# Edge attributes of a max convolution as two scaled fp16 parts turned on TensorE, with three-chunk comparisons in the build and tables rounded in four pieces

## What was changed

The attributes are scaled by a power of two, taken from a bound on their absolute values, and split into two fp16 parts; four column blocks hold first part, rest, first part, rest, so that one matmul with 128 rows (weights' first part twice, weights' rest twice) gives the product that two matmuls gave. In the first max convolution TensorE turns them (eight 128 x 128 transposes a unit into one PSUM bank), ScalarE copies them to SBUF and stores them for the second convolution, which loads them with an ordinary DMA. The bound comes from ScalarE, which sums absolute values of attribute chunks during the build. The comparisons with the places in a tile are made for three chunks (one window) instead of six. The node table is rounded in four pieces, and a product's matmuls wait for the piece that they read.

```diff
-PAIR = 2
+PAIR = 1
...
+        attr_banks = [psX[:, b * QUAD:(b + 1) * QUAD].bitcast(F16).rearrange("q (r p) -> q r p", p=P) for b in range(2)]
...
+        CUTS = [(0, 6), (6, 16), (16, 32), (32, NT)]
...
 
+                def load_attr(d, buf, after=True):
+                    if after:
+                        sp.wait_ge(e_summed, d - 1)
+                    sp.dma_start(attr_chunk[buf], attr_chunks_d[bass.ds(d, 1), :, :].rearrange("t p m -> p (t m)")
+                                 ).then_inc(e_at[buf], 16)
...
+                    load_attr(i * 2 + 1, 1)
                     load_windows(i * 2 + 2, 0, i + 1)
+                    load_attr(i * 2 + 2, 0)
                 sp.wait_ge(s_ast[0], 16 * (NT // 2 + 2))
                 sp.wait_ge(s_ast[1], 16 * (NT // 2 + 1))
...
 
-            def load_unit(v, m):
-
-                sp.dma_start_transpose(attr_t[:, m, :].unsqueeze(1), perm_d[bass.ds(v * UNIT, UNIT), :]
-                                       ).then_inc(c_unit[m], 16)
+            def load_unit(v, m, i):
+
+                if i == 1:
+                    sp.dma_start(attr_t[:, m, :], attr_d[bass.ds(v, 1), :, :].rearrange("a q e -> q (a e)")
+                                 ).then_inc(c_unit[m], 16)
                 sp.dma_start(lines[:, m, :, :].rearrange("p k e -> p (k e)"),
...
                 nc.tensor.matmul(psM[:, 0:2], ones[0:1, :], powers[:, :], start=True, stop=True).then_inc(s_peakt, 1)
-                pe.wait_ge(s_rest, 2 * (k + 1))
 
             def product(k):
 
                 spread_scales(k)
+                first_tiles = [t0 for t0, _ in CUTS]
 
                 def tile(i, r, landed):
                     pe.wait_ge(s_at[r], landed)
                     pe.wait_ge(s_dev, i * RING + (NT * k + r + 1))
                     for t in range(NT):
+                        if r == 0 and t in first_tiles:
+                            pe.wait_ge(s_rest, len(CUTS) * k + first_tiles.index(t) + 1)
                         last = nc.tensor.matmul(psF[r % 2][:, 0:PARTS * D], adj[:, r, t, :],
                                                 parts[:, t, :, :].rearrange("p s d -> p (s d)"),
                                                 start=(t == 0), stop=(t == NT - 1))
...
+                        if i == 0:
+                            pe.wait_ge(c_attr, u + 1)
+                        pe.wait_ge(c_unit[m], unit_count(i, k_))
                     cols = slice(h * QUAD, (h + 1) * QUAD)
-                    for part in range(PARTS):
-                        nc.tensor.matmul(bank[0:D, :], edge_w[:, part, :], attr_t[0:3 * DE, m, cols],
-                                         start=(part == 0), stop=False)
+                    nc.tensor.matmul(bank[0:D, :], edge_w[:, 0, :], attr_t[:, m, cols], start=True, stop=False)
                     if h == 0:
...
 
+                def turn_attr(v, v0, m):
+                    split = split_by[phase_of(v0)][0]
+                    pe.wait_ge(c_copied, v + 1)
+                    if v0 >= 2:
+                        pe.wait_ge(c_attr, v - 1)
+                    for r in range(8):
+                        last = nc.tensor.transpose(attr_banks[v0 % 2][:, r, :], split[:, m, r, :], ident_h)
+                    last.then_inc(c_turned, 1)
+
                 def step(u, u0, m, k_, gs, at, n):
                     for h in range(2):
                         messages(u, u0, m, k_, gs[h], h)
                         if u0 >= 1:
                             turn(u * 2 + (h - 2), h)
-
+                        if i == 0 and h == 0:
+                            turn_attr(u + 4, u0 + 4, m)
+
+                if i == 0:
+                    for v in range(4):
+                        turn_attr(v, v, v)
                 all_units(pe, step)
                 turn(2 * UNITS - 2, 0)
                 turn(2 * UNITS - 1, 1)
...
                 act.wait_ge(s_scales, k + 1)
-                for t0, t1 in NODE_HALVES:
+                for t0, t1 in CUTS:
                     nc.scalar.activation(parts[:, t0:t1, 0, :], table[:, t0:t1, :], ACT.Copy, scale=scales[:, 0:1]
                                          ).then_inc(s_cut, 1)
...
                                        banks[j % 4][:, 0:NT * W].rearrange("p (t w) -> p t w", w=W)).then_inc(s_wev, 1)
+                        if j == WPT // 2:
+                            act.wait_ge(e_at[buf], turn * 16 + 16)
+                            nc.scalar.activation(attr_chunk[buf], attr_chunk[buf], ACT.Abs,
+                                                 accum_out=attr_sums[:, bass.ds(d, 1)]).then_inc(e_summed, 1)
...
                     split, raw = split_by[phase_of(v0)][0], raw_by[phase_of(v0)][m]
                     act.wait_ge(c_raw[m], landed)
-                    nc.scalar.copy(split[:, m, :, 0:DE], raw[:, 1:9, 0:DE].bitcast(F32)).then_inc(c_top, 1)
-
-                def second_part(v, v0, m):
+                    nc.scalar.activation(split[:, m, :, :].rearrange("p r (a c) -> p r a c", a=2)[:, :, :, 0:DE],
...
+                def copy_rest(v, v0, m):
                     split = split_by[phase_of(v0)][0]
-                    act.wait_ge(c_r1, v + 1)
-                    nc.scalar.copy(split[:, m, :, DE:2 * DE], cut_rest[:, m % 2, :, :]).then_inc(c_mid, 1)
-
-                def store_split(v, v0, m):
-                    split, line_parts = split_by[phase_of(v0)][0:2]
...
-                                  split[:, m, :, :].rearrange("p r c -> p (r c)")).then_inc(c_put[m], 16)
+                    nc.scalar.copy(split[:, m, :, 3 * DE:P], split[:, m, :, DE:2 * DE]).then_inc(c_copied, 1)
+
...
+                def keep_turned(v, v0, m, kept):
+                    act.wait_ge(c_turned, v + 1)
+                    if v0 >= UR:
+                        act.wait_ge(c_fwd, v * 2 - 6)
+                        act.wait_ge(c_kept[m], kept)
+                    nc.scalar.copy(attr_t[:, m, :].rearrange("q (p r) -> q r p", r=8), attr_banks[v0 % 2]
+                                   ).then_inc(c_attr, 1)
+                    act.wait_ge(c_attr, v + 1)
+                    act.dma_start(attr_d[bass.ds(v, 1), :, :].rearrange("a q e -> q (a e)"), attr_t[:, m, :]
+                                  ).then_inc(c_kept[m], 16)
+
...
-                        act.wait_ge(c_put[m7], k7 * 32)
+                        act.wait_ge(c_put[m7], k7 * 16)
+                        act.wait_ge(c_turned, u + 4)
                         first_part(u + 7, u0 + 7, m7, k7 * 32 + 32)
-                        second_part(u + 6, u0 + 6, (m + 6) % UR)
+                        keep_turned(u + 4, u0 + 4, m, k_ * 16 + 16)
                     for h in range(2):
...
+                        if i == 0 and h == 0:
+                            copy_rest(u + 5, u0 + 5, (m + 5) % UR)
+                            store_lines(u + 5, u0 + 5, (m + 5) % UR)
...
                 one_hots(NT - 1, 0)
+                dve.wait_ge(e_summed, NT)
+                link(V_.tensor_reduce(attr_bound[:, :], attr_sums, AX.X, ALU.max))
...
                 dve.sem_inc(s_scales, 1)
-                for half, (t0, t1) in enumerate(NODE_HALVES):
-                    dve.wait_ge(s_cut, 2 * k + half + 1)
+                for n, (t0, t1) in enumerate(CUTS):
+                    dve.wait_ge(s_cut, len(CUTS) * k + n + 1)
                     V_.scalar_tensor_tensor(parts[:, t0:t1, 1, :], table[:, t0:t1, :], scales[:, 0:1],
                                             parts[:, t0:t1, 0, :], ALU.mult, ALU.subtract).then_inc(s_rest, 1)
...
-                    link(V_.memset(split_by[0][0][:, :, :, 3 * DE:P], 0.0))
                     dve.sem_inc(c_none, 1)
+                    link(V_.tensor_copy(ident_h, ident[:, :]))
+                    dve.sem_inc(s_to_pe, 1)
+                    dve.wait_ge(s_from_pe, 3)
+                    powers_of(LEAST_EXPONENT)
+                    dve.sem_inc(s_to_pe, 1)
+                    dve.wait_ge(s_from_pe, 4)
+                    link(V_.tensor_copy(edge_scales[:, :], psM[:, 0:2]))
+                    dve.sem_inc(c_ready, 1)
                 make_scales(k, LEAST_EXPONENT_CONV)
-                whole = bn_a[0:3 * DE, :]
-                link(V_.tensor_scalar(whole, emats[:, i, :], scales[0:3 * DE, 0:1], None, ALU.mult))
-                link(V_.tensor_copy(edge_w[:, 0, :], whole))
-                link(V_.tensor_tensor(edge_w[:, 1, :], whole, edge_w[:, 0, :], ALU.subtract))
+                whole = bn_a[:, :]
+                link(V_.tensor_scalar(whole, emats[:, i, :], edge_scales[:, 1:2], scales[:, 0:1], ALU.mult, ALU.mult))
+                link(V_.tensor_copy(edge_w[:, 1, :], whole))
+                link(V_.tensor_copy(edge_w[0:2 * DE, 0, :], whole[0:2 * DE, :]))
+                link(V_.tensor_tensor(edge_w[2 * DE:P, 0, :], whole[2 * DE:P, :], edge_w[2 * DE:P, 1, :], ALU.subtract))
                 dve.sem_inc(c_w, 1)
...
-                def first_rest(v, v0, m):
-                    split, raw = split_by[phase_of(v0)][0], raw_by[phase_of(v0)][m]
```

(101 more changed lines are left out.)

39 lines of the change are left out of this document (16 added, 23 removed).

## The computation

```python
# layers 0 to 2, five times in all: a sum over the edges
out = jax.ops.segment_sum(h[row2] * norm[:, None], col2, num_segments=n)
# layer 3, twice: a maximum over the edges
def _egnn_conv(x, src, dst, edge_attr, W_msg, W_edge, W_root, b):
    msg = x[src] @ W_msg + edge_attr @ W_edge
    agg = jax.ops.segment_max(msg, dst, num_segments=x.shape[0])
    agg = jnp.where(jnp.isneginf(agg), 0.0, agg)
    return agg + x @ W_root + b
c1 = jax.nn.leaky_relu(_egnn_conv(X, src, dst, edge_attr, W1_msg, W1_edge, W1_root, b1))
c2 = jax.nn.leaky_relu(_egnn_conv(c1, src, dst, edge_attr, W2_msg, W2_edge, W2_root, b2))
```

## Baseline

| | before |
|---|---|
| median of three runs | 8264.1 us |
| profiled execution, its own time | 8255.59 us |
| its span | 8253.8 us |
| mean granted TensorE clock | 0.745 |
| TensorE, VectorE, ScalarE, GpSimd busy | 54%, 46%, 14%, 35% |
| stage | stretch of the span, us |
| scatter by GpSimd, with a slow part of the build beside it | 180 to 2370 |
| rest of the build | 2370 to 2960 |
| five products and what lies between | 3080 to 4400 |
| first max convolution | 4546 to about 6390 |
| second max convolution | about 6590 to 8200 |

### One profiled run, no edit

The page is one execution under the profiler, slowest core; times in us unless marked ns, Lnnn a source line. Parts: engine busy times, 40 slices in busy tenths (PEclk is TensorE's granted clock), DMA queues, the critical chain, the costliest instruction groups (busy, mean ns, idle before and its releaser), DMA issues. The chain is left out here.

```text
span 8253.8 us, 107306 instructions
## 1 busy us (share of the span) xinstructions
PE 4432.5 (54%) x30285; PEld 2992.7 (36%) x30285; DVE 3774.5 (46%) x9043; ACT 1154.7 (14%) x2456; POOL 2876.1 (35%) x2989
## 2 busy tenths in 40 slices
PE   6111001010148859966985666666666566757675
PEld 1000000000024439966985333333333444434443
DVE  5100000000059982544555565555666555545555
ACT  0000000000025530002112111111111211101110
POOL 1777777777630000000000323333323233343333
PEclk7555555555579979987987887888888788878887
DMA  3111111111123329863863877777877466656665
GB/s 94 35 32 32 25 34 33 32 32 34 33 64 112 106 89 370 340 271 152 342 278 128 198 196 187 196 187 203 207 190 193 114 163 167 161 149 166 167 163 150
DMA packets 1053516, 1202.47 MB, mean 146 GB/s; under 512 B 743652, under 2 KB 905060, under 8 KB 1015273
## 3 DMA queue, kind: packets, MB, share of 16 engines
q1 hardware_dynamic: 732508, 771.60, 31.3%
q10 hardware_dynamic: 224532, 309.74, 10.7%
q0 software_dynamic: 96256, 118.68, 7.0%
HBM read 746.66 MB, written 341.75 MB: 132 GB/s over the span
## 5 line engine op out<-in xcount | busy, mean ns | idle before, releaser
L817 POOL DMA_INDIRECT sorted_edges_scratch<-staging,picks x1568 | 1534.7, 979 | 610.5 <-issue 488.3
L1582 DVE TENSOR_SCALAR region<-region 128x392 f16<-128x392 f16 x2352 | 594.3, 318 | 1448.2 <-remote 1213.8
L1133 PE MATMUL psF<-region 128*96 128x512 f16 x3288 | 859.9, 405 | 520.4 <-DVE region L1934 365.4
L1035 PE MATMUL psF<-region 128*128 128x192 f16 x12005 | 1003.2, 248 | 41.0 <-DVE region L1842 41.0
L1035 PEld LDWEIGHTS psF<-region 128*128 128x128 f16 x12005 | 1000.6, 99 | 42.9 <-issue 41.4
L887 POOL DMA_INDIRECT V<-group_scan_scratch,ends_u x600 | 602.6, 1004 | 1141.0 <-DMA group_scan_scratch<-region 965.4
L887 POOL DMA_INDIRECT H<-group_scan_scratch,ends_u x600 | 593.8, 990 | 1125.2 <-DMA group_scan_scratch<-region 873.6
L887 POOL DMA_INDIRECT Z<-group_scan_scratch,ends_u x100 | 96.8, 968 | 2324.9 <-DMA group_scan_scratch<-region 2210.7
L974 PE MATMUL psF<-region 128*128 128x392 f16 x1176 | 320.7, 386 | 994.9 <-issue 595.6
L1945 DVE TENSOR_TENSOR_SCAN yT<-region,yT,psF 96x512 f32<-96x512 bf16 x420 | 534.7, 1273 | 600.4 <-issue 267.7
L1334 ACT COPY region<-psB 128x384 f32<-128x384 f32 x836 | 399.9, 478 | 2572.4 <-remote 1231.0
(11 more groups left out here) (327 smaller groups left out, 4768.3 us busy)
## 6 DMA issues: line engine op xcount, KB each, us to landing
region<-adjacency_scratch SPq DMA_DIRECT2D x245, 1568.0 KB, 8.3
region<-sorted_lines_scratch SPq DMA_DIRECT2D x424, 512.0 KB
group_scan_scratch<-region ACTq DMA_DIRECT2D x836, 192.0 KB
adjacency_scratch<-region ACTq DMA_DIRECT2D x49, 1568.0 KB
sorted_attr_scratch<-staging ACTq DMA_DIRECT2D x110, 256.0 KB
staging<-in_edge_rows POOLq DMA_DIRECT2D x56, 476.0 KB
sorted_attr_scratch<-Z ACTq DMA_DIRECT2D x104, 256.0 KB
sorted_edges_scratch<-staging,picks POOLq DMA_INDIRECT x1568
```

Source lines behind the costliest of these rows:

```text
L817: nc.gpsimd.indirect_dma_start(raw_d[ph], bass.IndirectOffsetOnAxis(ap=picks[:, b, r:r + 1], axis=0), staging[:, b, r, :], None).then_inc( ...
L1035: last = nc.tensor.matmul(psF[r % 2][:, 0:PARTS * D], adj[:, r, t, :], parts[:, t, :, :].rearrange("p s d -> p (s d)"), start=(t == 0), st ...
L1133: last = nc.tensor.matmul(bank[0:D, :], parts[:, tile, part, :], hot[:, m % 2, t, cols], start=False, stop=(t == len(tiles) - 1 and part = ...
L1582: last = V_.tensor_scalar(hot_key[:, j % 4, c, :], place_h, own_key[:, buf, e:e + 1], None, ALU.is_equal)
```

## Expected

It counted four stages, with TensorE back to back in the second max convolution outside stalls. From 8264 us it took 70, 120 and 25 off and added 25: 8074, stated as 8070 us, range 7870 to 8230.

## Measured

Slower: a run takes 16.3% more time than it did.

| | before | after |
|---|---|---|
| median of ten runs each | 8244.4 us | 9583.5 us |
| ratio, 95% interval | | 1.163 (1.160 to 1.166) |
| profiled execution, its own time | 8255.6 us | 9581.7 us |
| its span | 8253.8 us | 9579.9 us |
| mean granted TensorE clock | 0.745 | 0.722 |

One of the ten runs after took 18,936 us, and the ratio leaves it out.

The account below looks back on a forecast made before the run.

Parts of the forecast that it names:

- ScalarE gains a copy of 1,024 columns: First max convolution: ScalarE gives one cast for a copy but gains a 1,024-column copy out of PSUM, estimated at 1 us.
- The first max convolution wins 0.6 us a unit, 120 us: First max convolution: work removed and added on three engines, plus transfers leaving the path, counted as 0.6 us a unit, 120 us.
- TensorE's eight turns: First max convolution: TensorE gains eight short turns a unit, estimated at 0.5 us, against 0.42 us removed.
- The DMA share of the stage: First max convolution: the store and transposing load leave the path and relieve a DMA share of 0.7 to 0.8.
- The named way to slower: Slower comparisons (125 us more), and ScalarE waiting for both slots' messages, costing the first max convolution 0.8 us a unit: 8380 us.
- The second max convolution wins 70 us: Second max convolution: ten matmuls a slot become nine, 2.28 us; about 160 of 209 units gain 0.42 us; stalls stay.
- The five products win 25 us: Products: a first piece of six tiles lets TensorE start after about 1.5 us; about 5 us each, 25 us in all.
- The build loses 25 us: Build: two 384-element comparisons cost about 75 ns more than one of 768; 0.6 us a tile, 25 us over 39 tiles.
- the loads and sums for the bound: Build: the sums of absolute values were said to fit into ScalarE's idle half; no cost was counted.
- Rows of three elements might halve the speed of the comparisons: Build, part of the strongest way to slower: three-element rows halve the speed of the comparisons, 125 us more.

## Review

### Why the prediction was wrong

The kernel became 16% slower, 9583.5 us against 8244.4, where 8070 us were forecast. The main cause is in the first of the two max convolutions, which went from 1964 to 3336 us. Two things of the change made it so, a slow copy and the order of one engine's program, and each was put right alone and with the other:

- After TensorE has turned the attributes of a unit (1,024 edges; there are 209 units), ScalarE copies the 1,024 columns from PSUM to SBUF. The copy writes fp16 elements at a step of eight, one in each 16 bytes. It takes 4.68 us. With adjacent elements written instead, and PSUM read at a step of 128 elements, it takes 0.99 us and the stage 2540 us: 796 us less.
- The order of ScalarE's step closes a loop. TensorE's turning of a unit waits for ScalarE's copy of the rests (the second fp16 parts of the attributes); that copy stands in ScalarE's program behind a copy of maxima which waits for TensorE's messages of the step before, and behind the 4.68 us copy. So both engines take turns instead of overlapping, 13.6 us a unit outside longer stops. With the copy of the rests one unit earlier in the order, the stage took 2379 us even with the slow copy, and TensorE's wait for it fell from 1585 to 82 us.

With both put right the stage took 1891 us and the kernel 8149.6 us, against 8259.3 us of the kernel before in the same session: 0.986 (0.983 to 0.990). The two parts are not to be added as if they were apart: the slow copy costs 796 us inside the loop and 488 us (2379 - 1891) outside it.

Part of the loop's price is TensorE's clock. In one unit, behind 7.05 us in which TensorE was idle, eight matmuls of 512 columns took 3.11 us at a granted clock of 0.55, and the next eight 1.89 us at 1.00. The granted clock of the stage was 0.81 before, 0.71 after, and 0.79 with both put right. With as many matmuls in the stage TensorE was busy for 1513 us after the change, 846 of them at the lower level of its clock (1.2 GHz), and for 1245 us with both put right, 272 of them at that level. So about 270 us of the stage are put down to the clock (an estimate). The low clock came with the waits and went with them; it was not changed by itself.

Point by point:

- ScalarE gains a copy of 1,024 columns, estimated at 1 us: this is the first step that failed. The prediction named no row for this size, while the diff shows the step of eight in the rearrangement of the output. It was 4.68 us. The Trainium skill, on the page "SBUF — State Buffer" in the section "Door 1: The DMA port swizzle", says that SBUF serves consecutive accesses to the same line of 16 bytes at full rate and that each access to a new line pays. The traces agree: one element in each 16 bytes cost 4.6 ns an element (4679 / 1024), against 0.97 for adjacent ones (991 / 1024). That the line, and not the step as such, sets the price is not shown, as no other step was tried.
- The first max convolution wins 0.6 us a unit, 120 us: this step failed by not following the chain of one unit. The terms were looked at engine by engine, as if the engines overlapped as before, and those with a size do not add up to 0.6 us: 0.5 us more on TensorE against 0.42 less, and 0.415 less on VectorE. The rest was put on the DMA transfers that leave the path. With the copy at 0.99 us, near the estimate, and the order of the change, the stage still took 2540 us, 576 more than before. With both put right the stage won 74 us of the 120. TensorE's eight turns took 0.6 us there, near the 0.5 forecast. The DMA share of the stage fell from 0.74 to 0.62, but the stops did not shrink with it: VectorE's idle stretches of over 5 us ahead of a scan added up to 540 us before and 665 us there. What causes these stops is open.
- The named way to slower had ScalarE wait for the messages of both slots of a unit before it frees a PSUM bank, 0.8 us a unit, for 8380 us in all (its own terms, 120 not won, 167 lost and 125 more in the build, would give 8486). It pointed at ScalarE's order, but at the wrong link, and at 0.8 us a unit where the stage lost 6.6 (1372 / 209). That wait stands ahead of the slow copy, and ScalarE idled 0.1 us ahead of it in all 213 copies together. Moving the slow copy to the end of ScalarE's step left the kernel at 9528 us; what binds is TensorE's wait for the copy of the rests.
- The second max convolution wins 70 us from nine matmuls a slot in place of ten: this held. Outside stops a slot fell from 2.49 to 2.27 us (2.28 forecast), and the stage by 61 us. The stops stayed, as forecast: 49 idle stretches of VectorE over 5 us ahead of a scan with 582 us before, and 49 with 555 us after.
- The five products win 25 us, as each starts on the first piece of its table: the mechanism was right, the size a little low. The five took 1283.9 us instead of 1320.4. TensorE's idle time on the rounded pieces fell from 41.0 to 13.0 us, which is 28 of the 36; where the other 8 us lie was not followed up.
- The build loses 25 us, as comparisons are made for three chunks in place of six: it lost 59. A comparison of 384 elements takes 411 ns, more than half of the 551 ns for 768, so two of 384 cost 271 ns more than one of 768, where 75 were forecast, and sixteen cost 2.2 us a tile more than eight. The tile took 16.7 us instead of 15.1 (the 200 us from 2700 us of the span hold 576 comparisons with the keys instead of 638, at 48 a tile). But with the comparisons put back to six chunks the build lost 43 us all the same, as VectorE then waited for the keys. So the loads and sums for the bound do not fit in for nothing, as the prediction had it: with them, and with six chunks, the keys come just late enough to matter. What delays the keys was not tried.
- Rows of three elements might halve the speed of the comparisons: they did not; 384 elements at half speed would take as long as 768, 551 ns. The Trainium skill, on the page "Vector Engine (DVE) Microarchitecture Reference", section "5.1 Performance modes", says that with two sources a pair of elements may span two rows of odd length. The trace agrees in that 411 ns are less than 551; the rows are still slower for each element.

The sum of the terms without the first max convolution is 59 - 36 - 7 - 61 - 1 = -46 us, so what the change does to the kernel is decided in that one stage. With both causes put right the kernel won 110 us (8259.3 - 8149.6) where 190 were forecast.

### What to carry to other kernels

Price a copy by the step of what it writes as well as by its element count. Here the same 1,024 elements took 4.68 us written at a step of eight and 0.99 us with the step on the side that reads PSUM. When work is added to an engine that hands buffers to another, follow one unit through both programs and count how many steps lie between a hand-over and its use; a hand-over from the step just before, behind a wait for the other engine, turned two overlapping engines into one here, and TensorE's granted clock fell with the waits. ScalarE's busy share of 14% before the change says nothing on that: here ScalarE had room for the copy and still set the pace.

### What was not expected of the hardware

- ScalarE wrote 1,024 fp16 elements to SBUF at a step of 16 bytes in 4.68 us and adjacent ones in 0.99 us; reading them from PSUM at a step of 128 elements instead of one changed nothing (991 ns both).
- A comparison of two fp16 sources with rows of three elements took 0.73 ns an element and with rows of six 0.55 (411 and 551 ns less a fixed part of 129 ns; that part is an estimate from two fp32 operations of the kernel before: 480 elements in 632 ns and 4,704 in 5058 ns, so 1.05 ns an element and 129 ns beside). In two other runs with the same comparisons the mean was 431 and 487 ns; why is open.
- Behind 7.05 us in which TensorE was idle, eight matmuls of 512 columns took 3.11 us at a granted clock of 0.55 (mostly the lower level, 1.2 GHz), and the eight after them 1.89 us at 1.00 (2.4 GHz). With one such stretch in each unit outside stops the granted clock of the stage fell from 0.81 to 0.71.
